# Another order of loads, weight splits and warm-up matmuls at the start of an attention and feed-forward kernel

### What does this kernel compute?

```python
def block(x, adj):                       # x (16, 512, 256) f32, adj (16, 512, 512) bool
    n = layernorm(x)
    q, k, v = (split_heads(n @ W) for W in (Wq, Wk, Wv))      # 4 heads of 64
    sim = einsum('bhid,bhjd->bhij', q, k) * 64 ** -0.5
    sim = where(adj[:, None], sim, -max_float)
    x = x + merge_heads(softmax(sim) @ v) @ Wo + bo
    n = layernorm(x)
    a = (normed(n) * ln_g + ln_b) @ attn_w.T + attn_b + n
    h = gelu(a @ fc1_w[e].T + fc1_b[e])                       # expert e of 8, 1024 wide
    y = h @ fc2_w[e].T + fc2_b[e]
    return x + gelu(y @ next_w.T + next_b)
```

### What does the change do?

The load of the second batch's x is issued behind the second and third part of the q, k and v weights instead of ahead of them. On ACT the high part of the weights' part 1 comes behind the two halves of x and the first k and q. On DVE the second half of x is normalised before the low part of the weights' part 0; the statistics and the normalisation of the second batch and the low part of the weights' part 2 come behind the first two mask steps, and the low part of part 1 comes behind the first k and q. On PE five more matmuls on zeros (`warm`) stand between the transposes and before the first products, and the q product of heads 2 and 3 (`qk`, 0, 2) comes behind the first three scores.

```diff
--- before.py
+++ after.py
@@ -41,8 +41,12 @@
     'pool', 'act', 'act', 'pool',
     'pool', 'pool', 'dve', 'pool',
 )
-PE_START = [('xT', 0, 0), ('xT', 0, 1), ('qk', 0, 0), ('qk', 0, 1), ('qk', 0, 2)]
+PE_START = [
+    ('xT', 0, 0), ('warm', 0, 0), ('warm', 0, 1), ('warm', 0, 2), ('xT', 0, 1), ('warm', 0, 3), ('warm', 0, 4),
+    ('qk', 0, 0), ('qk', 0, 1),
+]
 PE_STEPS = {
+    (0, 0): [('qk', 0, 2)],
     (0, 1): [('qk', 0, 3)],
     (2, 2): [('v', 0, 0)],
     (5, 0): [('v', 0, 1)],
@@ -85,7 +89,7 @@
     (35, 0): [('nextb', 1, 0), ('nextb', 1, 1), ('nextb', 1, 2), ('next', 1, 3)],
     (47, 2): [('nextb', 1, 3)],
 }
-ACT_START = [('wqkv', 0, 0), ('x', 0, 0), ('wqkv', 0, 1), ('x', 0, 1), ('k', 0, 0), ('q', 0, 0)]
+ACT_START = [('wqkv', 0, 0), ('x', 0, 0), ('x', 0, 1), ('k', 0, 0), ('q', 0, 0), ('wqkv', 0, 1)]
 ACT_STEPS = {
     (0, 0): [('wqkv', 0, 2), ('k', 0, 1), ('q', 0, 1)],
     (0, 3): [('q', 0, 2)],
@@ -146,13 +150,14 @@
     (54, 0): [('z', 1, 3)],
 }
 DVE_START = [
-    ('stats1', 0, 0), ('stats1', 0, 1), ('normx', 0, 0), ('wqkv', 0, 0), ('normx', 0, 1), ('x', 0, 0),
-    ('stats1', 1, 0), ('x', 0, 1), ('stats1', 1, 1), ('wqkv', 0, 1), ('normx', 1, 0), ('k', 0, 0),
-    ('q', 0, 0), ('wqkv', 0, 2),
+    ('stats1', 0, 0), ('stats1', 0, 1), ('normx', 0, 0), ('normx', 0, 1), ('wqkv', 0, 0), ('x', 0, 0),
+    ('x', 0, 1), ('k', 0, 0), ('q', 0, 0), ('wqkv', 0, 1),
 ]
 DVE_STEPS = {
-    (0, 0): [('q', 0, 1), ('normx', 1, 1)],
-    (0, 3): [('k', 0, 1)],
+    (0, 0): [('wqkv', 0, 2), ('q', 0, 1), ('k', 0, 1), ('stats1', 1, 0)],
+    (0, 3): [('stats1', 1, 1)],
+    (1, 1): [('normx', 1, 0)],
+    (2, 1): [('normx', 1, 1)],
     (1, 3): [('q', 0, 2)],
     (3, 0): [('k', 0, 2)],
     (3, 2): [('q', 0, 3)],
@@ -487,9 +492,9 @@
             load_x(0)
             load_wqkv(0)
             sp.dma_start(adj_words[:, 0], adj_d[0]).then_inc(adj_in[0], 16)
-            load_x(1)
             load_wqkv(1)
             load_wqkv(2)
+            load_x(1)
             sp.dma_start(cols[:], columns).then_inc(cols_in, 16)
             sp.dma_start(w_raw_sq, w_sq.rearrange("w (c p) n -> p w c n", p=P)).then_inc(wsq_in, 16)
             sp.dma_start(bo_rows[:], b_o.partition_broadcast(P)).then_inc(bo_in, 16)
```

### What did one profiled run look like?

The page is one execution under the profiler, slowest core; times in us unless marked ns, Lnnn a source line. Parts: engine busy times, 40 slices in busy tenths (PEclk is TensorE's granted clock), DMA queues, the critical chain, the costliest instruction groups (busy, mean ns, idle before and its releaser), DMA issues.

```text
span 167.8 us, 2362 instructions; the slowest of 8 cores (164.2 to 167.8 us)
## 1 busy us (share of the span) xinstructions
PE 157.8 (94%) x752; PEld 116.2 (69%) x752; DVE 115.7 (69%) x271; ACT 108.2 (64%) x213; POOL 71.2 (42%) x85
## 2 busy tenths in 40 slices
PE   7768799999999999999998899999999999999992
PEld 2257365777666766678766678888978788888872
DVE  1678997588789798999999994544885742532123
ACT  3215767699798999999684979837035527961131
POOL 1474988276785598657172456005360000000000
PEclk9978955899999999999999999999999999999999
DMA  4897170000000016000000000000000010000003
GB/s 116 232 282 153 12 240 4 0 0 4 0 0 0 0 45 210 0 0 4 0 0 0 0 0 0 6 0 0 2 0 4 0 62 32 4 0 31 0 0 125
DMA packets 6510, 6.58 MB, mean 39 GB/s; under 512 B 481, under 2 KB 6242, under 8 KB 6498
## 3 DMA queue, kind: packets, MB, share of 16 engines
q1 hardware_dynamic: 6498, 6.43, 13.7%
HBM read 5.38 MB, written 1.05 MB: 38 GB/s over the span
## 4 chain that ended last, share of the span: by engine, by line
PE 72%; ACT 8%; DVE 6%; DMA 5%; POOL 4%; issue 3%; SPq 2%; DVEq 0%; POOLq 0%
PE work_ps L518 28%; PE pT_ps L637 7%; PE score_ps L693 7%; PE pT_ps L693 7%; PE score_ps L627 6%; DMA w_raw<-in_w_qkv 5%; PE score_ps L626 4%; PE work_ps L710 3%; PE o_ps L652 3%; PE o_ps L651 3%; ACT qk L761 2%; ACT pT_hi L761 2%; ACT probs L794 2%; PE work_ps L722 1%; POOL x_rows L1153 1%
## 5 line engine op out<-in xcount | busy, mean ns | idle before, releaser
L1169 POOL TENSOR_TENSOR probs<-probs,inv_total 128x512 f32<-128x512 f32 x26 | 27.1, 1046 | 18.3 <-DVE inv_total L1014 18.3
L919 DVE TENSOR_TENSOR pT_lo<-pT_ps,pT_hi 128x512 fp32r<-128x512 f32 x32 | 21.9, 684 | 4.6 <-ACT pT_hi L761 4.5
L1007 DVE CUSTOM_DVE_ANT_0 probs<-score_ps,mask 128x512 f32<-128x512 f32 x32 | 21.7, 681 | 3.2 <-PE score_ps L627 2.8
L794 ACT ACTIVATE probs<-probs,shift 128x512 f32<-128x512 f32 x32 | 22.9, 715 | 0.9 <-DVE shift L1007 0.8
L637 PE MATMUL pT_ps<-ident,probs 128*128 128x128 f32 x128 | 20.6, 284 | 1.7 <-DVE pT_lo L919 1.7
L761 ACT ACTIVATE pT_hi<-pT_ps 128x512 fp32r<-128x512 f32 x32 | 18.9, 592 | 4.9 <-PE pT_ps L637 4.6
L919 DVE TENSOR_TENSOR wqkv_split<-hid,qk 128x512 fp32r<-128x512 f32 x16 | 12.2, 765 | 14.3 <-ACT qk L761 14.3
L637 PEld LDWEIGHTS pT_ps<-ident,probs 128*128 128x128 f32 x128 | 13.7, 140 | 8.9 <-issue 6.8
L627 PE MATMUL score_ps<-wqkv_split,qk 64*128 64x512 f32 x32 | 16.8, 524 | 0.0
L761 ACT ACTIVATE qk<-work_ps 64x512 fp32r<-64x512 f32 x24 | 14.2, 592 | 3.9 <-PE work_ps L518 3.4
L853 ACT ACTIVATE hid<-work_ps,cols 128x512 f32<-128x512 f32 x16 | 10.9, 683 | 8.2 <-PE work_ps L518 7.9
(11 more groups left out here) (118 smaller groups left out, 365.0 us busy)
## 6 DMA issues: line engine op xcount, KB each, us to landing
w_raw<-in_w_fc SPq DMA_DIRECT2D x2, 1024.0 KB, 5.6
x_rows<-in_x SPq DMA_DIRECT2D x4, 256.0 KB, 5.8
w_raw<-in_w_qkv SPq DMA_DIRECT2D x3, 256.0 KB, 7.4
hid<-in_w_sq SPq DMA_DIRECT2D x1, 768.0 KB, 8.1
adj_words<-in_adj SPq DMA_DIRECT2D x2, 256.0 KB, 6.3
out<-mask SPq DMA_DIRECT2D x4, 128.0 KB, 1.7
out<-n_rows SPq DMA_DIRECT2D x4, 128.0 KB, 1.8
bo_rows<-in_b_o SPq DMA_DIRECT2D x1, 128.0 KB, 7.5
```

The source lines that it names most:

```text
L794: A(probs[:, i, :], probs[:, i, :], ACT.Exp, bias=shift[:, i:i + 1], scale=-1.0, accum_out=total[:, i:i + 1]).then_inc(exp_done, 1)
L919: V.tensor_tensor(dst, src, f32(hi), ALU.subtract).then_inc(done, 1)
L1007: V.tensor_tensor_reduce(out=probs[:, i, :], in0=score_ps[g % 2][:], in1=mask[:, b, t, :], scale=-SCALE, scalar=3.0e38, op0=ALU.add, op1=A ...
L1169: G.tensor_tensor(probs[:, i, :], probs[:, i, :], inv_total[:, i:i + 1].broadcast_to([P, TOKENS]), ALU.mult).then_inc(probs_done["pool"], 1)
```

### How fast was the old version?

| | before |
|---|---|
| time, median of 3 runs | 168.56 us (167.08 to 169.15) |
| span of the profiled execution, slowest core (core 0) | 167.8 us |
| spans of the other cores | 164.2 to 165.8 us |
| PE busy | 157.8 us (94%) |
| DVE busy | 115.7 us (69%) |
| ACT busy | 108.2 us (64%) |
| POOL busy | 71.2 us (42%) |
| mean granted clock of TensorE, core 0 / core 6 | 0.959 / 0.985 |
| chain that ended last, by engine | PE 72%, ACT 8%, DVE 6%, DMA 5%, POOL 4% |

### What happened to the run time?

The kernel now needs 3.6% more time.

The changed kernel takes 174.32 us (median of 4 runs, 173.79 to 174.42) against 168.5 us before (4 runs, 167.08 to 169.15): a ratio of 1.0355, with a 95% interval of 1.03 to 1.0411. It is about 3.5% slower, and every core is: in the profiled executions the cores' spans are 170.8 to 172.5 us, against 164.2 to 167.8 us. Ratios, and spans given over several runs, leave out executions in a slower state, which mostly shows as a lower granted clock on the cores of one die.

What follows compares the result with a forecast made beforehand. The prediction took DVE, almost never idle from 13.22 us, and PE, full beyond 33 us, as the bounds. It summed 0 from the order and about 0.5 us gained from the clock to 168.0 us, between 165.8 and 170.0 us.

Steps and rivals of the forecast that it cites:

- DVE's own delay: On DVE: the k low part starts at about 13.5 us, the fifth mask step lands within about 0.4 us of before.
- what the change removes: Before the first scores: the wait for the second weight load goes, and the first scores start some 2 us earlier.
- It carries the same operations before the fifth mask step in either order: On DVE: one low part less there (0.69 us gained), but statistics of 0.75 plus 0.25 us are paid for later.
- Beyond 33 us PE is full: From 33 us on: an early start is kept only if PE got work done earlier, which it mostly hasn't.
- The clock term: Ahead of the first products: five extra warm-up matmuls may spare cores a low stretch; up to 1 us, about 0.5 counted.
- The way to the slow side: PE idles about 2 us before the scores and again behind DVE; a low stretch costs 2 us more: 170.5 us.

### Why was the prediction wrong?

The prediction was 168.0 us, between 165.8 and 170.0 us, with 0.80 on a time within 2% of before. Measured were 174.32 us.

**The main cause.** The statistics and the normalisation of the second batch were moved behind the first scores on DVE (the deferral). POOL works in order, and its roots for that batch (the reciprocal standard deviations), two bias additions and a set of masks stand ahead of its first softmax division. With DVE's statistics 10 us later, POOL waited up to 9.5 us and then did 7.2 us of that work where it held everything back; the first division started at 32.3 us instead of 24.5 us. PE, which transposes only divided tiles, was busy for 4.1 of 9.0 us from 24 to 33 us on a core where it had been full: 2.8 us of the gap were the wait for POOL's division, 1.8 us a wait for a late DVE mask step. The deferral alone, put into the kernel before, gave 177.09 us (1.053 of before), and the changed kernel without it, with the second batch loaded early again, gave 168.75 us (1.002): it is both enough and needed. Reordering POOL's table alone in the changed kernel, so that the first division no longer stands behind the late work, gave 171.84 us. That is 2.5 of the 5.8 us; on the median core of a run it is 4.6 of 6.0 us. So POOL's queue is the larger part on an ordinary core, and the rest is DVE's own delay and, on the slowest cores, a low clock, which no run takes apart.

**Right: what the change removes.** The copy of the second half of x was forecast at about 9.5 us and came at 9.27 us; DVE's first k low part was forecast at about 13.5 us and came at 13.76 us; the first scores were forecast some 2 us earlier and came 2.5 us earlier (15.21 against 17.69 us).

**The step that failed: "It carries the same operations before the fifth mask step in either order".** This weighed DVE by its own work and never asked who waits for what it puts off. The other engine that reads the statistics is POOL, whose order the diff leaves alone. The forecast priced the deferral at 1.0 us of DVE's time and had 0 us for the new order in its sum; the deferral cost 8.6 us by itself.

**Mis-sized: DVE's own delay.** The fifth mask step on DVE (mask and row maximum of the fifth tile) was to land within 0.4 us of where it was. It came at 27.84 us instead of 26.02 us (core 6 of either kernel), and PE waited 1.8 us for it. Some 0.7 of these 1.8 us are DVE operations that ran longer beside POOL: a division took 1.58 instead of 0.49 us and a normalisation 1.31 instead of 0.73 us, while a low part of weights that had taken 1.67 us beside POOL now took 0.69 us (1.1 + 0.6 - 1.0). The statistics put off, less the low part done earlier, are the 0.3 us that the forecast had, about 0.5 us were waits for scores, and 0.3 us are small shifts. DVE's work was the same only in number of operations.

**Half right: "Beyond 33 us PE is full" and so an early start is not kept.** PE was full from 33 to 60 us after the change too (27.00 of 27.00 us), but at a clock of 0.91, and ahead of that it stood idle, which the forecast did not have. Where the deferral was taken out, the scores began at 15.0 us and the kernel took 168.75 us, no less than before; its median core was 0.7 us faster. With the bias additions put behind the first divisions as well it took 166.86 us (0.987 of before, 0.983 to 0.991), while the same POOL edit on the kernel before took 168.99 us (0.991 to 1.001). That gain lies in the slowest core and not in the median one (164.5 us with and without the edit): without the edit, two cores of one execution had a DVE normalisation of 2.8 instead of 0.7 us beside a POOL addition and finished some 2 us behind the others. So little of the early start is kept on an ordinary core, as forecast, and the 1.9 us that the kernel's time gained go, by the traces, with the removal of such a meeting of POOL and DVE, which the forecast did not have.

**The clock term.** With the extra warm-up matmuls the clock was 1.00 from 10.4 to 13.9 us on all eight cores, where six had between 0.50 and 0.71 before. But six of the eight cores then had 0.51 to 0.62 from 17.6 to 20.8 us, behind a PE wait of 2.0 us, and one had 0.50; before, the lowest of eight was 0.82 there. Behind the wait for POOL all eight had 0.88 to 0.91 from 33 to 60 us. The forecast of 0.5 us gained did not show. The parts of the change that held no deferral, this one among them, made no difference that could be measured (168.75 us); the matmuls were not tried by themselves.

**The way to the slow side** was put at 170.5 us, outside of the stated range, by PE idle about 2 us before the scores and again behind DVE's work, with a low clock after it. Both waits came (2.0 us before the first scores, 1.8 us for the fifth mask step), and so did the low clock. What was missing is the wait of 2.8 us for POOL, which ended last, and the loss was 5.8 us instead of 2.

### What carries over to other kernels?

When a change puts an operation off on one engine, follow its result to the engine that reads it, and there to everything that stands behind the reader in the same queue: an engine with slack by its busy share (POOL, 42%) can hold back the whole pipeline if the late item is ahead of an urgent one. If work is moved later on one engine, move its readers later too, and the work that needs nothing of it ahead of them. And where the time is that of the slowest core, compare that core with an ordinary one: without the deferral, a POOL addition that met a DVE normalisation on two cores stood behind the kernel's time, and a late first division on an ordinary core did not show in it.

### What did the runs show of the hardware?

DVE operations grew when POOL ran beside them. A subtraction with both inputs in SBUF (0.69 us elsewhere) took 2.44 us when it started 0.47 us after a POOL addition of 2.36 us, and ended 0.55 us after it. Such subtractions that started 0.15, 1.25 and 1.71 us after an addition of the same size took 2.76, 1.67 and 1.22 us and ended 0.55 us after it as well: the length depends on the start and the end does not, as if each waited for the addition and then ran. The other way round, an addition that started 0.16 us after such a subtraction took 2.77 us instead of 2.37 us. The Trainium skill ("SBUF — State Buffer", section "Who interferes with whom") says that such an instruction and a GpSimd one that reads SBUF exclude each other, the first to issue holding the shared read interface to its end. These rows agree with it. A division by a column went from 0.49 to 1.58 us, and in the changed kernel without the deferral to 1.92 us, and ended 0.29 us after POOL's addition both times. Moving POOL's work in time therefore changes DVE's durations, and the sum of DVE's operations is not a constant.

A gap of PE can cost more than its length: 4.9 us idle from 24 to 33 us (core 6 of the changed kernel) were followed by a stretch at 0.91, worth another 2.4 us by the arithmetic of its rows (an estimate), and transposes that took 0.66 us at full clock took 1.11 us there. Since the metric is the slowest of eight cores, such stretches on one or two cores decide it: 169.9 and 170.1 us on two cores against 165.6 to 167.3 us on the other six, in one execution of the kernel with POOL's table reordered.
